# Layer 0 of a relational graph network: features gathered first, sums transformed into blocks kept on chip

### What is the reference?

```python
def rgcn_conv(h, src, dst, edge_type, w_rel, w_root, bias):
    xw = jnp.einsum('nd,rde->rne', h, w_rel)
    msg = xw[edge_type, src]
    onehot = jax.nn.one_hot(edge_type, NUM_REL, dtype=h.dtype)
    count = jax.ops.segment_sum(onehot, dst, num_segments=num_nodes)
    inv = jnp.where(count > 0, 1.0 / jnp.maximum(count, 1.0), 0.0)
    msg = msg * inv[dst, edge_type][:, None]
    agg = jax.ops.segment_sum(msg, dst, num_segments=num_nodes)
    return agg + h @ w_root + bias
...
h = jnp.maximum(_layernorm(x), 0.0)                          # 1250 x 768
h = jnp.concatenate([h, node_emb[node_type]], axis=-1)       # + 128 columns, 3 node types
h = relu(rgcn_conv(h, src, dst, edge_type, w_rel1, w_root1, b1))   # 896 -> 896
h = relu(rgcn_conv(h, src, dst, edge_type, w_rel2, w_root2, b2))   # 896 -> 768
h = relu(rgcn_conv(h, src, dst, edge_type, w_rel3, w_root3, b3))   # 768 -> 768
return x + h
```

### Which lines change?

Layer 0 no longer makes messages. In the rounds of counting the roots of all seven blocks are multiplied and evicted, with their bias, into f32 blocks on chip. After the counts, for one relation at a time, the six feature tiles of all nodes (kept by node, as high and low halves) are multiplied with that relation's counts; the sums are evicted as high and low halves, and seven transforms with that relation's weights follow, each scaled by the inverse degrees and added to its f32 block. The node types are counted per destination in the same matmuls that give the degrees. Weights of layer 0 come one matrix and block at a time, through two buffers, and the largest magnitudes of layer 0's relation weights and of layer 1's weights are searched in this stage. Node types are also loaded by node, behind x. Layers 1 and 2 keep their blocks.

```diff
+ROOT_ROUNDS = 5
+LEAD = ROUNDS - T[0] * ROOT_ROUNDS
...
+            sp.dma_start(type_n[:, 0:NODE_TILES - 1], node_type[0:FULL_ROWS].rearrange("(j p) -> p j", p=P),
+                         allow_slow_non_contiguous=True).then_inc(small_in, 16)
+            sp.dma_start(type_n[0:LAST_ROWS, NODE_TILES - 1:NODE_TILES],
+                         node_type[FULL_ROWS:N].rearrange("(p a) -> p a", a=1)).then_inc(small_in, 16)
...
+            for kt in range(ROW_TILES):
+                fill_rows(scan_fill(0, kt), 0, RELS, kt)
+            for t in range(T[0]):
+                fill_block(own_fill(0, t), RELS, t)
+            for r in range(RELS):
+                turn = r + 1
+                for kt in range(ROW_TILES):
+                    fill_rows(scan_fill(turn, kt), 0, r, kt)
+                fill_block(own_fill(turn, 0), r, 0)
+                sp.wait_ge(inverted, r + 1)
+                for at in range(0, P, LO_ROW):
+                    sp.dma_start(inv[at:at + TYPES, r, :], inv[TYPES:2 * TYPES, r, :]).then_inc(inv_patched, 16)
+                for t in range(1, T[0]):
+                    fill_block(own_fill(turn, t), r, t)
+                    if turn < RELS:
+                        fill_next(turn, t - 1)
+                if turn < RELS:
...
+            def take_first_root(t):
+                act.wait_ge(root_ready, t + 1)
+                if t == 0:
+                    act.wait_ge(h0n_lo, NODE_TILES)
+                for c, (c0, cw) in enumerate(CHUNKS):
+                    last = nc.scalar.activation(sum_chunk(t, c), root_bank(t, c)[:, 0:cw], ACT.Identity,
+                                                bias=bias_sb[:, t:t + 1],
+                                                scale=sc0[:, RELS, BACK0:BACK0 + 1])
+                last.then_inc(root_taken, 1)
...
+            evict_round(LEAD - 1, lambda: high_w0(0, own_fill(0, 0)))
+            for t in range(T[0]):
+                base = LEAD + t * ROOT_ROUNDS
+                evict_round(base, lambda: high_embeddings(t))
+                evict_round(base + 1, (lambda: take_first_root(t - 1)) if t else None)
+                evict_round(base + 2)
+                evict_round(base + 3, (lambda: high_w0(t + 1, own_fill(0, t + 1))) if t < T[0] - 1 else None)
+                evict_round(base + 4, ahead=t < T[0] - 1)
+            take_first_root(T[0] - 1)
...
+            def scan_rows(q, l, column):
+                dve.wait_ge(raw_in[q % 2], fill_count(q))
+                V.tensor_reduce(tile_max[:, column:column + 1], raw0[q % 2][:, 0:T[l] * P], AX.X, ALU.max,
+                                apply_absolute_value=True).then_inc(raw_used, 1)
...
+            def relation_degrees(r):
                 dve.wait_ge(degrees_ready, r + 1)
                 for c, (c0, cw) in enumerate(CHUNKS):
-                    ins = V.tensor_scalar(inv[:, r, c0:c0 + cw], trio[:, r % 2, c, 0:cw], 1.0, None, ALU.max)
+                    ins = V.tensor_scalar(inv[:, r, c0:c0 + cw], trio[:, 1, c, 0:cw], 1.0, None, ALU.max)
+                then(ins)
+                joined(degree_join(r), 0, inv[:, r, :])
+                then(V.tensor_copy(c0_(r, A_MAX), over_all[:, 0:1]))
+                then(scale_of(c0_(r, A_MAX), c0_(r, A_SCALE), c0_(r, A_BACK), 0.5))
+                V.tensor_scalar(c0_(r, A_HOT), c0_(r, A_SCALE), HOT, None, ALU.mult).then_inc(a_scaled, 1)
+                dve.wait_ge(types_hi, r + 1)
+                lo = hot_type[HI_AGAIN:HI_AGAIN + TYPES]
+                for c, (c0, cw) in enumerate(CHUNKS):
+                    ins = V.scalar_tensor_tensor(out=lo[:, c0:c0 + cw], in0=trio[HI_AGAIN:HI_AGAIN + TYPES, 1, c, 0:cw],
+                                                 scalar=c0_(r, A_HOT)[HI_AGAIN:HI_AGAIN + TYPES], in1=lo[:, c0:c0 + cw],
+                                                 op0=ALU.mult, op1=ALU.subtract)
                 ins.then_inc(degrees_taken, 1)
-                if r == 0:
-                    dve.wait_ge(degrees_taken, 1)
-                    V.reciprocal(inv[:, 0, :], inv[:, 0, :]).then_inc(inverted, 1)
-            dve.wait_ge(degrees_taken, RELS)
-            V.reciprocal(inv[:, 1, :], inv[:, 1, :]).then_inc(inverted, 1)
-
+                V.reciprocal(inv[:, r, :], inv[:, r, :]).then_inc(inverted, 1)
...
+            def low_aggregate(r, k):
+                dve.wait_ge(agg_hi, FULL * r + k + 1)
+                for c, (c0, cw) in enumerate(CHUNKS):
+                    ins = V.scalar_tensor_tensor(out=h_a[:, 1, k, c0:c0 + cw], in0=trio[:, k % 2, c, 0:cw],
+                                                 scalar=c0_(r, A_SCALE), in1=h_a[:, 0, k, c0:c0 + cw],
+                                                 op0=ALU.mult, op1=ALU.subtract)
+                ins.then_inc(agg_lo, 1)
...
+            def first_add_relation(r, t):
+                dve.wait_ge(rel_ready, T[0] * r + t + 1)
+                dve.wait_ge(inv_patched, 16 * (P // LO_ROW) * (r + 1))
+                for c, (c0, cw) in enumerate(CHUNKS):
+                    nth = 3 * (T[0] * r + t) + c
+                    V.scalar_tensor_tensor(out=part[:, 0:cw], in0=trio[:, t % 2, c, 0:cw],
+                                           scalar=c0_(r, BACK0), in1=inv[:, r, c0:c0 + cw],
+                                           op0=ALU.mult, op1=ALU.mult).then_inc(rel_taken, 1)
+                    dve.wait_ge(rel_taken, nth + 1 + SLOT_CREDIT)
+                    if r == 0:
+                        dve.wait_ge(root_taken, t + 1)
+                    V.tensor_tensor(sum_chunk(t, c), sum_chunk(t, c), part[:, 0:cw],
+                                    ALU.add).then_inc(rel_added, 1)
...
+                relation_degrees(r)
+                for k in range(FULL):
+                    low_aggregate(r, k)
+                    for kt in range(2 * k, min(2 * k + 2, ROW_TILES)):
+                        scan_rows(scan_fill(turn, kt), 0, kt)
+                    if k == 3:
+                        first_weight_scales(weight_join(0, r), r)
+                        if r == RELS - 1:
+                            dve.wait_ge(w0_scaled, MATS)
+                            then(V.tensor_reduce(c_(0, W_MAX), sc0[:, :, W_MAX], AX.X, ALU.max))
+                            then(next_h_scale(0))
+                    if k == FULL - 2:
+                        low_w0(block_of(r, 0), own_fill(turn, 0))
+                for t in range(T[0]):
+                    low_embeddings(block_of(r, t))
+                    if t:
+                        first_add_relation(r, t - 1)
+                        if r == RELS - 1:
+                            first_finish(t - 1)
+                    if t < T[0] - 1:
+                        low_w0(block_of(r, t + 1), own_fill(turn, t + 1))
+                    if turn < RELS:
+                        for i in range(2):
+                            scan_rows(next_fill(turn, t, i), 1, SCAN1_COL + 2 * ROW_TILES * r + 2 * t + i)
+                    elif t == 0:
+                        weight_scales(1, weight_join(1))
+            low_w(1, 0, 1, True)
+            first_add_relation(RELS - 1, T[0] - 1)
+            low_w(1, 1, 2, True)
+            first_finish(T[0] - 1)
...
+            def embeddings(o):
+                pe.wait_ge(raw_used, own_fill(o // T[0], o % T[0]) + 1)
+                if o in (T[0], T[0] + 1):
+                    pe.wait_ge(root_taken, T[0] - 1)
+                elif 2 <= o < T[0]:
+                    pe.wait_ge(root_taken, o - 1)
+                elif o >= T[0] + 2:
+                    pe.wait_ge(emb_split, o - 1)
+                for n, (part_e, pw) in enumerate(((0, 0), (0, 1), (1, 0))):
+                    last = M.matmul(emb_bank(o), emb_t[:, part_e, :], split0[o % 2][:, FULL, pw, :],
+                                    start=(n == 0), stop=(n == 2))
+                last.then_inc(emb_ready, 1)
+            PASSES = [(k, ph, pw) for k in range(FULL) for ph, pw in ((0, 0), (0, 1), (1, 0))]
+            def first_pass(o, n, bank):
+                k, ph, pw = PASSES[n]
+                for c, (c0, cw) in enumerate(CHUNKS):
+                    M.matmul(bank(c)[:, 0:cw], split0[o % 2][:, k, pw, :], h_a[:, ph, k, c0:c0 + cw],
+                             start=(n == 0), stop=False)
+            def first_types(o, bank):
+                for c, (c0, cw) in enumerate(CHUNKS):
+                    last = M.matmul(bank(c)[:, 0:cw], emb_ws[o % 2][0:EMB_ROWS, :], hot_type[0:EMB_ROWS, c0:c0 + cw],
+                                    start=False, stop=True)
+                return last
+            def first_root(t):
+                def bank(c):
+                    return root_bank(t, c)
+                def step(n):
+                    if n == 0:
+                        embeddings(t)
+                        return
+                    if n == RING:
+                        pe.wait_ge(emb_split, t + 1)
+                    steps, done = (ROOT_ROUNDS - 1) * RING, n - RING
```

(203 more changed lines are left out.)

654 lines of the change are left out of this document (302 added, 352 removed).

### Where does the old version spend its time?

One profiled execution on the slowest core, in us unless ns is written; L12 is line 12 of the kernel. 1 busy time (PEld: TensorE's weight loads), 2 busy tenths in 40 slices (PEclk: granted clock), 3 DMA queues, 4 the chain that ended last, 5 costly groups with the idle time before them and its releaser, 6 DMA issues.

```text
span 1644.2 us, 28319 instructions
## 1 busy us (share of the span) xinstructions
PE 1530.1 (93%) x8768; PEld 863.5 (53%) x8768; DVE 756.2 (46%) x1526; ACT 431.4 (26%) x822; POOL 13.7 (1%) x20
## 2 busy tenths in 40 slices
PE   1379597999999999999999999999999999999997
PEld 1234253555555555555565656555555655556564
DVE  6889797862434334344424242433333242333323
ACT  5689797012021212111111202020211212011110
POOL 2000000000000000000000000000000000000000
PEclk9999799999999999999999999999999999999998
DMA  6611110011120202020211112020301011020100
GB/s 227 217 39 46 39 45 1 1 39 45 38 64 19 72 11 83 19 64 20 64 40 44 45 38 61 22 64 19 98 1 54 16 54 44 26 69 0 44 16 16
DMA packets 96251, 79.07 MB, mean 48 GB/s; under 512 B 4194, under 2 KB 84720, under 8 KB 96216
## 3 DMA queue, kind: packets, MB, share of 16 engines
q1 hardware_dynamic: 88536, 74.80, 14.5%
q10 hardware_dynamic: 7680, 3.84, 0.8%
HBM read 74.79 MB, written 3.84 MB: 48 GB/s over the span
## 4 chain that ended last, share of the span: by engine, by line
PE 86%; DVE 5%; ACT 4%; issue 2%; DMA 1%; DVEq 1%; SPq 0%; ACTq 0%; POOL 0%
PE trio L1183 37%; PE pair L1128 35%; PE trio L1147 11%; PE trio L1089 1%; ACT counts L446 1%; DVE inv L771 1%; DMA msg<-in_L_gnn_w_root_dram 1%; ACT inv L458 1%; DVE counts L777 1%; ACT part L483 1%; DVE inv L768 1%; DVE inv L949 0%; PE trio L1225 0%; PE trio L1308 0%; DMA w_raw<-in_L_gnn_w_root_dram 0%
## 5 line engine op out<-in xcount | busy, mean ns | idle before, releaser
L1183 PE MATMUL trio<-counts,msg 128*128 (+2 forms) x3240 | 573.8, 339 | 0.6 <-DVE inv L945 0.6
L1183 PEld LDWEIGHTS trio<-counts,msg 128*128 (+2 forms) x3240 | 316.3, 98 | 254.6 <-issue 1.9
L1128 PE MATMUL pair<-w_split,h_a 128*128 128x384 f16 (+1 forms) x2340 | 401.8, 327 | 0.0
L1128 PEld LDWEIGHTS pair<-w_split,h_a 128*128 (+2 forms) x2340 | 231.2, 101 | 149.6 <-issue 11.4
L855 DVE SCALAR_TENSOR_TENSOR msg<-pair,sc,msg 128x384 f16<-128x384 f32 (+2 forms) x180 | 111.2, 618 | 429.3 <-ACT msg L540 427.2
L540 ACT ACTIVATE msg<-pair,sc 128x384 f16<-128x384 f32 (+2 forms) x180 | 104.6, 581 | 614.8 <-PE pair L1128 614.7
L958 DVE SCALAR_TENSOR_TENSOR part<-trio,sc,inv 128x416 f32<-128x416 f32 x171 | 111.3, 651 | 298.3 <-PE trio L1183 294.2
L1128 PE MATMUL pair<-w_split,h_b 128*128 128x384 f16 (+1 forms) x1260 | 205.7, 326 | 0.0
L1128 PEld LDWEIGHTS pair<-w_split,h_b 128*128 (+2 forms) x1260 | 126.5, 100 | 78.5
L1147 PE MATMUL trio<-h_a,w_split 128*128 128x416 f16 (+2 forms) x702 | 132.3, 339 | 0.0
L841 DVE SCALAR_TENSOR_TENSOR w_split<-w_raw,sc,w_split 128x2048 f16<-128x2048 f32 (+2 forms) x38 | 76.0, 2001 | 96.3 <-ACT w_split L476 94.6
(11 more groups left out here) (138 smaller groups left out, 602.1 us busy)
## 6 DMA issues: line engine op xcount, KB each, us to landing
w_raw<-in_L_gnn_w_rel_dram SPq DMA_DIRECT2D x39, 384.0 KB, 3.2
w_raw<-in_L_gnn_w_rel_dram SPq DMA_DIRECT2D x57, 256.0 KB, 3.3
w_raw<-in_L_gnn_w_rel_dram SPq DMA_DIRECT2D x39, 192.0 KB, 2.7
msg<-in_L_gnn_w_rel_dram SPq DMA_DIRECT2D x12, 448.0 KB, 5.5
w_raw<-in_L_gnn_w_root_dram SPq DMA_DIRECT2D x13, 384.0 KB, 3.6
w_raw<-in_L_gnn_w_root_dram SPq DMA_DIRECT2D x19, 256.0 KB, 4.5
w_split<-in_L_gnn_w_rel_dram SPq DMA_DIRECT2D x9, 448.0 KB, 5.7
h_b<-in_x_dram SPq DMA_DIRECT2D x6, 576.0 KB
```

Source lines behind the costliest of these rows:

```text
L1128: last = M.matmul(pair[0:rows, bank, 0:RELS * P], stationary, moving, start=(i == 0), stop=(i == len(passes) - 1))
L1183: last = M.matmul(trio[:, slot, c, 0:cw], msgs[pm][0:rows, bass.ds(j, 1), r * P:(r + 1) * P].rearrange("p j e -> p (j e)"), counts[0:rows, ...
```

### What were the times without the change?

| what | before |
|---|---|
| time, median of 3 runs | 1644.92 us |
| time of the profiled execution | 1645.93 us |
| its span | 1644.2 us |
| TensorE (PE) busy | 1530.1 us, 93% |
| VectorE (DVE) busy | 756.2 us, 46% |
| ScalarE (ACT) busy | 431.4 us, 26% |
| first and last matmul of the counts (L1089) start | 83.9 and 276.2 us |
| ScalarE busy from 200 to 250 us | 46.08 of 50 us |
| VectorE busy from 200 to 250 us | 46.30 of 50 us |
| TensorE busy from 200 to 250 us | 48.50 of 50 us |
| mean granted TensorE clock | 0.989 |

### What was predicted before the run?

TensorE was taken to bound the stretch after the counts: 35 us gained there (467 to about 432) plus 7 us from counts ending earlier gave 1603 us, range 1582 to 1632.

### Faster or slower?

Change in run time: -2.8%.

| what | before | after |
|---|---|---|
| time, median | 1645.12 us (4 runs) | 1600.09 us (4 runs) |
| span of the profiled execution | 1644.2 us | 1597.9 us |
| TensorE busy, matmuls | 1530.1 us, 8768 | 1484.9 us, 8518 |
| VectorE busy | 756.2 us | 791.1 us |
| ScalarE busy | 431.4 us | 415.8 us |

The ratio of the times is 0.9724, with a 95% interval of 0.9713 to 0.9736: the changed kernel is 45 us faster.

A forecast was written before the change was run, and what follows sets the result against it.

The forecast's parts named there:

- The stage from the degrees to layer 0's last split: From the end of the counts to layer 1's complete input: TensorE sets it; 467 us becomes about 432, a gain of 35.
- The pace of VectorE: In the transform blocks of layer 0: sums 4.2 us, split 1, two scans 2, some weight wait; near 10 against TensorE's 10.7.
- The case it named for losing: VectorE and two weight buffers pace 21 blocks at 12.5 us, costing 38; counts end 5 later; 1653 us; slower 0.06.
- The step that failed: the reciprocal: After the counts: a wait of about 11 us around the first reciprocal (8.0 us) goes, standing behind two aggregations of 10.6.
- TensorE's own matmuls (191, 215, 5 and 18 us): Layer 0's stage after the counts: aggregation 191 us, transforms 215, embeddings 5, degrees near 18; 430 us together.
- Two terms that were mis-sized and cancelled: Counts begin near 90 us and take 180 us in place of 194.6, so they end some 7 us earlier.
- the delay behind the node types: Before the counts: small loads awaited behind x move keys, zeroing, statistics and transposes later by about 10 us.
- the price of the four matrices that are no longer scanned there: Before the counts: seven scans of four matrices leave; no separate size stated, little won, counts begin near 90 us.

### Why was the prediction right?

**The main cause.** The kernel won 45 us because layer 0 gathers six tiles of features in place of seven blocks of messages, in a stage that TensorE fills. That takes away 180 of 1260 matmuls of 0.177 us. Aggregating one tile twice, so that seven are gathered again, cost 32.9 us (1600.1 to 1633.0). The stage from the degrees to layer 0's last split fell from 467.9 to 430.9 us, and TensorE was idle for about 1 us of it in either kernel (0.6 and 1.0); the prediction had put it at 432. The other 9.3 us between the two profiled executions came ahead of the counts (3.1), in them (4.7) and behind the stage (1.5).

**Transforms and messages nearly cancel.** The prediction put 21 transforms of 57 matmuls at 215 us and 5 more for embeddings. They take 10.27 us each, 216 us with the embeddings. Before, the same stage held five blocks of 190 message matmuls at 0.172 us and 57 root matmuls at about 0.18, with 5 us of embeddings some 220 us (950 x 0.172 + 285 x 0.18 + 5). So this exchange gave some 4 us of the stage's 37. The two blocks of messages that had been laid beside the counts moved behind them, and five roots moved the other way.

**The pace of VectorE.** The prediction gave VectorE near 10 us a block against TensorE's 10.7, inside but close (its own terms, 220 us for 21 blocks, make 10.5). A block of the first relation has 9.6 against 10.27 in the trace. In the last relation, where the blocks are also finished, VectorE came nearer: it was busy for 43.45 us from 650 to 700 us. The case it named for losing, with VectorE and the weight buffers at 12.5 us a block, did not come: TensorE was busy for 50.0 of 50 us in each of three stretches read earlier in the stage, and for 48.97 in that last one, with its one rest at the change of layers.

**The step that failed: the reciprocal.** The prediction read the 11.2 us between the first degrees and the first gather, with a reciprocal of 8.0 us in the chain of waits, as a wait of TensorE that would go. It was no wait. The row of the gather on the profile's page, which the forecast had at hand, gives 0.6 us of idle time before all its 3240 matmuls. TensorE did the degrees of the other two relations in the 11.2 us and was idle for 0.64. With that reciprocal moved behind all degrees, the kernel before took 1645.87 against 1646.25 us. The sum was not harmed, because the new stage was added up from TensorE's own matmuls (191, 215, 5 and 18 us), and the 11 us were no term of it. The chain names what ended last at each step; it does not say that the engine at the end of it was idle.

**Two terms that were mis-sized and cancelled.** The prediction let the counts begin near 90 us and take 180; they began at 80.8 and took 189.8. That they ended at 270.6 us, where the two terms make 270, was luck: one term was 9 us too late and the other 10 us too short.

For the start, it had the delay behind the node types nearly right: 10 us forecast, 8.2 measured, and giving those types a wait of their own took 7.7 us off the kernel (8.7 by the ratios to the kernel before). What failed, as far as the traces show, is the price of the four matrices that are no longer scanned there, for which it left about 4 us (10 us of delay, yet only 6 us later than 83.8). The chain of the kernel before has 7.85 and 6.61 us of waiting for weights at 50.6 and 63.0 us, and from the first transpose of x to the first count it took 39.0 us (44.9 to 83.9), where it now takes 28.2 (52.6 to 80.8). No run put the scans back alone.

For the counts, it gave the roots no price of their own. They have one: without their feature matmuls the counts end 7.4 us earlier, although some 68 us of matmuls are left out. The other 2.4 us stay open. TensorE was granted half its clock (0.50, the 1.2 GHz level) from 60 to 100 us, through the transposes and the first counts, where the profiled execution of the kernel before had 1.00 (2.4 GHz). That is not shown to be a cause: the kernel before with its reciprocal moved also had 0.50 from 60 to 100 us, and its degrees began at 276.5 us, no later than the 278.4 of the kernel before itself.

The node types arrive one four-byte element at a time: in the first 20 us 1420 packets of under 512 bytes were moved, 156 in the kernel before, and the 1250 nodes make the most of the difference. The Trainium skill, DMA: Bandwidth & Descriptors, section Rules for kernel authors, says of a strided last dimension that it "Lowers to one descriptor per element"; the packets of this trace agree with that. The second of their two loads kept the issuing queue for 7.06 us, and everything that waited for them started at 19.1 us:

```profile
7.38 7.06 SPq L413 DMA_DIRECT2D h_b<-in_node_type_dram  x1
```

They also stand behind the 3.75 MB of x: from 8 to 16 us, 411 GB/s were moved, and from there to 19.1 us 267. How much of the lateness is x and how much the single elements is not shown, since no run loaded them in another way or another place.

### What carries over to other kernels?

Where a matrix product follows a gather, count what passes through the gather in either order: here six tiles of input features against seven of output columns decided 32.9 of the 37 us, and the move of messages and roots between stages some 4. Before a wait in the chain is put into a sum as a gain, look at what the bounding engine did in that time; if it was busy with other work, taking the wait away gives nothing. And a small load that joins a semaphore which the first instructions wait for is worth its own semaphore, since a delay at the very start went to the end almost undiminished here (8.2 us of delay, 7.7 us of time).

### What did the runs show of the hardware?

Less work for TensorE lowered its clock: without the roots' feature matmuls (378 of 0.18 us) the granted clock from 100 to 250 us was 0.55 in place of 0.89, the counting matmuls took a mean of 478 ns in place of 356, and the first degrees behind them took 7.52 us in place of 5.46. The degrees so gave back 2.1 us of what leaving the matmuls out had saved.

A load of 1250 four-byte elements, 5 KB, is not a small one: the second of its two instructions, for 98 of them, held the issuing queue for 7.06 us, and its data landed 11.55 us after its start, behind x; the median of 42 later loads of 448 KB of weights was 4.0 us. Awaited on its own the same load held the queue for 6.96 us, and the first count came 8.2 us earlier.

TensorE's clock differed between executions of one kernel: in 13 timed executions of the kernel before, the mean granted clock was 0.987 to 0.989 in six and 0.971 to 0.973 in seven, and their times overlap (1643.5 to 1647.1 and 1644.0 to 1648.5 us).
